# Unit-matrix turns between the first matmuls, and two roundings placed earlier in the first cell

## What was changed

Four things are changed. In the first projection (slots, cell 0) four turns of the unit matrix are issued ahead of each of the matmuls kt = 1, 2 and 3. ScalarE rounds piece 3 of the weights, the first value and gate piece, ahead of the slots' exponentials. ScalarE rounds batch 1 of x ahead of the exponentials of cell 0's softmax, where it did so behind them. VectorE writes the low parts of batch 1 in two halves: two ahead of cell 0's softmax and two behind the second copy of the kept values, where all four stood ahead of that copy. Batches 2 and 3 stay where they were.

```diff
--- before.py
+++ after.py
@@ -599,10 +599,12 @@
                 slots_high(act)
                 values_high(act, cell, 0)
             values_high(act, cell, 1)
+            if first(cell):
+                x_high(act, 1)
             act.wait_ge(ok_less_top, cell.count(1, 1))
             flat = ok[:].rearrange("p c h m -> p (c h m)")
             nc.scalar.activation(flat, flat, ACT.Exp).then_inc(exp_done, 1)
-            if cell.b < B - 1:
+            if 0 < cell.b < B - 1:
                 x_high(act, cell.b + 1)
             if last:
                 car.prep_high(act, 0, PREP[0])
@@ -649,8 +651,8 @@
             x_high(act, 0)
             split_high(act, 0, 1, None)
             split_high(act, 0, 2, None)
+            split_high(act, 0, 3, None)
             slots_scalar(act, Cell(None, 0))
-            split_high(act, 0, 3, None)
             queries_scalar(act, Cell(None, 0))
             split_high(act, 0, 4, None)
             split_high(act, 0, 5, None)
@@ -753,8 +755,8 @@
                                                in1=part(i, 0).bitcast(F32), op0=ALU.mult,
                                                op1=ALU.subtract).then_inc(wo_lo_done, 1)
 
-        def x_low(dve, b):
-            for kt in range(KT):
+        def x_low(dve, b, parts=range(KT)):
+            for kt in parts:
                 dve.wait_ge(xt_hi_done, b * KT + kt + 1)
                 nc.vector.tensor_tensor(xt_lo[b][:, kt, :], acc[:, b * CH + kt, :],
                                         xt_hi[b][:, kt, :].bitcast(F32), ALU.subtract).then_inc(xt_lo_done, 1)
@@ -785,6 +787,8 @@
 
             flat = ok[:].rearrange("p c h m -> p (c h m)")
             groups = ok[:].rearrange("p c h m -> p (c h) m")
+            if first(cell):
+                x_low(dve, 1, (0, 1))
             dve.wait_ge(ok_summed, cell.count(1, 1))
             dve.wait_ge(rz_tok_done, cell.count(1, 1))
             nc.vector.tensor_tensor(flat, OB[:], rz_tok[:].rearrange("p c n -> p (c n)"),
@@ -817,8 +821,10 @@
             for c in range(CH - 1):
                 if c > 0 or not first(cell):
                     keep_values(c)
-                if c == 0 and cell.b < B - 1:
+                if c == 0 and 0 < cell.b < B - 1:
                     x_low(dve, cell.b + 1)
+                if c == 1 and first(cell):
+                    x_low(dve, 1, (2, 3))
                 if c == 0 and cell.b == CELLS - 2:
 
                     dve.wait_ge(added, CH * (CELLS - B + 1))
@@ -901,7 +907,7 @@
                 last = nc.tensor.matmul(out_, ll, rh, start=False, stop=(k == n - 1))
             return last if done is None else last.then_inc(done, 1)
 
-        def feature_proj(pe, m, i, done):
+        def feature_proj(pe, m, i, done, between=None):
 
             bk, before = p_turn(m.shifted(-1), "sqk"[i])
             wait_read(pe, p_read, before)
@@ -909,6 +915,8 @@
             if first(m):
                 pe.wait_ge(w_hi_done, i + 1)
                 for kt in range(KT):
+                    if between is not None and kt > 0:
+                        between(4)
                     if i == 0:
                         pe.wait_ge(xt_hi_done, kt + 1)
                     nc.tensor.matmul(PB[bk][:], wsqk_hi[:, i, kt, :], xt_hi[b][:, kt, :], start=(kt == 0), stop=False)
@@ -1098,7 +1106,7 @@
 
             m = Cell(None, 0)
             keep_warm(16)
-            feature_proj(pe, m, 0, s_proj)
+            feature_proj(pe, m, 0, s_proj, keep_warm)
             feature_proj(pe, m, 1, q_proj)
             feature_proj(pe, m, 2, k_proj)
             scores_ahead(pe, m)
```

## What the kernel has to compute

```python
q, k, v, s = heads(x @ Wq), heads(x @ Wk), heads(x @ Wv), clip(heads(x @ Ws), -32, 32)
z = cumlogsumexp(s, axis=2)                      # over the tokens
g = exp(concat([z[:, :, :1], z[:, :, :-1]], 2) - z)
p = exp(s - z)
# first scan: hk = hk * g_t + k_t p_t ; ok_t = q_t hk     (q scaled by DK ** -0.5)
# second scan: hv = hv * g_t + p_t v_t ; ov_t = softmax(ok_t) hv
o = ov * rsqrt(mean(ov ** 2, -1) + 1e-5) * g_norm
x = layernorm(x + (o * silu(x @ Wg)) @ Wo)
h = relu(x @ W1 + b1); alpha = softmax(h @ W2 + b2)
x = layernorm(x + sum_k alpha_k * (U_k @ (V_k @ x)))
```

## Baseline

| | |
|---|---|
| median of 3 runs | 1333.09 us (1331.21 to 1334.08) |
| profiled execution | 1334.07 us, span 1332.3 us |
| TensorE matmuls busy | 1320.4 us (99%) |
| TensorE weight loads busy | 1136.6 us (85%) |
| VectorE, ScalarE, GpSimd busy | 813.7, 473.2, 275.7 us |
| share of TensorE in the chain that ended last | 97% |
| DMA | 35.92 MB, mean 27 GB/s |
| granted TensorE clock, mean | 1.0 |

### Its profile

One profiled execution on the slowest core, in us unless ns is written; L12 is line 12 of the kernel. 1 busy time (PEld: TensorE's weight loads), 2 busy tenths in 40 slices (PEclk: granted clock), 3 DMA queues, 4 the chain that ended last, 5 costly groups with the idle time before them and its releaser, 6 DMA issues.

```text
span 1332.3 us, 20219 instructions
## 1 busy us (share of the span) xinstructions
PE 1320.4 (99%) x8096; PEld 1136.6 (85%) x8096; DVE 813.7 (61%) x1559; ACT 473.2 (36%) x1391; POOL 275.7 (21%) x254
## 2 busy tenths in 40 slices
PE   8999999999999999999999999999999999999998
PEld 7888888888888888888888888888888888888886
DVE  4766666555666665566665566666556657656754
ACT  4434332343333433333334333333333333432221
POOL 3112311131112310231114111221123112122211
PEclk9999999999999999999999999999999999999999
DMA  6002100010000100010001000010000210000010
GB/s 228 34 32 69 44 10 8 1 48 9 17 1 24 33 17 0 21 37 16 1 1 48 9 17 1 24 33 17 1 25 25 64 33 1 1 0 32 21 44 32
DMA packets 37468, 35.92 MB, mean 27 GB/s; under 512 B 7680, under 2 KB 28160, under 8 KB 37376
## 3 DMA queue, kind: packets, MB, share of 16 engines
q1 hardware_dynamic: 37376, 34.64, 8.5%
HBM read 30.43 MB, written 4.19 MB: 26 GB/s over the span
## 4 chain that ended last, share of the span: by engine, by line
PE 97%; DVE 1%; DMA 1%; ACT 0%; POOL 0%; issue 0%; SPq 0%; POOLq 0%
PE p L899 19%; PE p L901 19%; PE p L900 19%; PE t L948 5%; PE s L973 3%; PE o L1087 3%; PE xb L1042 2%; PE o L1023 2%; PE o L1021 2%; PE p L973 2%; PE t L1087 2%; PE s L1359 2%; PE s L1361 2%; PE s L1360 2%; PE xb L995 2%; PE o L1020 2%
## 5 line engine op out<-in xcount | busy, mean ns | idle before, releaser
L899 PE MATMUL p<-wvg_hi,xt_hi 128*128 128x512 f32 x512 | 206.0, 402 | 0.6 <-POOL wvg_lo L469 0.6
L900 PE MATMUL p<-wvg_lo,xt_hi 128*128 128x512 f32 x512 | 199.8, 390 | 0.0
L901 PE MATMUL p<-wvg_hi,xt_lo 128*128 128x512 f32 x512 | 199.8, 390 | 0.0
L546 ACT ACTIVATE v_tok<-p 128x256 f32<-128x256 f32 x128 | 49.6, 387 | 314.0 <-PE p L901 314.0
L708 DVE SCALAR_TENSOR_TENSOR gate<-th,p 128x256 f32<-128x256 f32 x128 | 53.9, 421 | 160.8 <-ACT th L550 157.2
L899 PE MATMUL p<-xt_hi,wsqk_hi 128*128 128x512 f32 x372 | 145.1, 390 | 0.0
L900 PE MATMUL p<-xt_lo,wsqk_hi 128*128 128x512 f32 x372 | 145.1, 390 | 0.0
L495 POOL TENSOR_TENSOR orstd<-ovar,minus_half 128x8 f32<-128x8 f32 x32 | 52.4, 1637 | 446.6 <-DVE ovar L853 446.6
L901 PE MATMUL p<-xt_hi,wsqk_lo 128*128 128x512 f32 x372 | 144.7, 389 | 0.0
L486 POOL TENSOR_TENSOR v_lo<-v_tok,v_hi 128x256 fp32r<-128x256 f32 x96 | 83.7, 887 | 200.5 <-ACT v_hi L555 200.5
L901 PEld LDWEIGHTS p<-wvg_hi,xt_lo 128*128 128x128 f32 x512 | 96.1, 188 | 21.3
(11 more groups left out here) (225 smaller groups left out, 2835.2 us busy)
## 6 DMA issues: line engine op xcount, KB each, us to landing
raw<-in_L_attn_Wv SPq DMA_DIRECT2D x32, 128.0 KB, 2.4
raw<-in_L_attn_Wg SPq DMA_DIRECT2D x32, 128.0 KB, 2.8
raw<-in_L_attn_Wo SPq DMA_DIRECT2D x16, 256.0 KB, 2.9
acc<-in_L_attn_hidden_states SPq DMA_DIRECT2D x4, 1024.0 KB, 5.6
out<-acc SPq DMA_DIRECT2D x16, 256.0 KB, 2.0
acc<-in_turned SPq DMA_DIRECT2D x3, 1024.0 KB, 8.0
raw<-in_L_attn_Ws SPq DMA_DIRECT2D x8, 256.0 KB, 2.8
raw<-in_L_attn_Wq SPq DMA_DIRECT2D x8, 256.0 KB, 2.8
```

Source lines behind the costliest of these rows:

```text
L546: nc.scalar.activation(v_tok[:, c, :], PB[bk][:, 0:VW], ACT.Copy).then_inc(v_done, 1)
L899: nc.tensor.matmul(out_, lh, rh, start=(k == 0), stop=False)
L900: nc.tensor.matmul(out_, lh, rl, start=False, stop=False)
L901: last = nc.tensor.matmul(out_, ll, rh, start=False, stop=(k == n - 1))
```

## Timing with the edit

New time over old: 0.9978, so close to no change.

The changed kernel took 1329.32 us (median of 16 runs, 1328.78 to 1331.30); the kernel before, beside it, 1332.89 us (16 runs, 1330.65 to 1334.08). The ratio is 0.9978, with a 95% interval of 0.9971 to 0.9984. The medians lie 3.57 us apart, the ratio makes 0.0022 x 1333 = 2.9 us. The profiled execution of the changed kernel took 1331.3 us, the slowest of its 16; that of the kernel before, 1334.08 us, is also the slowest of its 16. Their spans lie 2.7 us apart.

The account below looks back on a forecast made before the run. TensorE, busy 99% of the span, was taken to bound the kernel; 2.4 us from the opening and 0.8 us from batch 1, together 3.2 us, gave 1329.9 us, from 1328.0 to 1332.4.

Parts of the forecast that it names:

- The sum: Whole change: 2.4 us from the opening's two parts and 0.8 us from batch 1, together 3.2 us.
- That all of an early gain reaches the end: TensorE's chain, before about 50 us: time cut from the opening should reach the end nearly whole.
- The opening, 2.4 us for turns and value piece: Start of the kernel: token pass should start near 20 us instead of 22.30 us, 2.4 us gained for both parts.
- 1.5 us net for the rate: First passes: half-rate work of about five microseconds shrinks to half, minus 2.5 us, less some 1.0 us delay by turns.
- the wait of 0.65 us: Ahead of the token pass: TensorE waits 0.65 us for the last value and gate piece's low part, released at 22.30 us.
- The full rate at 8 to 9 us instead of 14 us: First passes: unbroken work from the turns brings the full matmul rate at 8 to 9 us, not 14 us.
- reads full: Opening: granted clock reads full, yet four 512-column matmuls take 1.91 us early, 1.07 us later, so about half rate.
- The ring turns 3 us sooner: Value and gate weights: rounding the first piece ahead of the exponentials turns the ring of three buffers some 3 us sooner.
- The cost of the turns: First passes: four turns cost about 0.9 us; the last two groups delay the passes by some 1.0 us.
- Batch 1, 0.8 us: Around cell 0's softmax: 1.36 us wait for kept values shortened, next pass still needs all four low pieces; 0.8 us gained.
- That the softmax starts a little later: Cell 0's softmax: starts perhaps 0.2 us later, in TensorE's shadow.
- The way to the other side: Opening and batch 1: no sooner full rate, turns' cost stays, rounding waits for its transfer; 1335 us, chance of slower 0.04.

## Looking back

### Why the prediction was right, and which of its terms were mis-sized

**The time and its direction were right.** The forecast was 1329.9 us (1328.0 to 1332.4), reached by taking 3.2 us off the measured start; the kernel took 1329.32 us. The chance of 0.58 went to a gain of over 0.2%; the measured 0.22% lies just there, and its interval (0.16% to 0.29%) reaches to both sides of the bound.

**The main cause.** No single part made the gain. Three stretches of TensorE's own chain before 38 us became shorter, and all of it reached the end, as TensorE is busy 99% of the span. With batch 1 of x left where it was, the other two parts (turns, and the first value and gate piece of the weights rounded earlier) had a ratio of 0.9987; with all three it was 0.9978: batch 1 is worth 1.2 us by that, and 1.4 less 0.1 us in its stage of the traces, the wait of 1.36 us for the copy of the kept values. With only the turns left out the ratio was 0.9987 as well, so the turns are worth 1.2 us; with the twelve turns ahead of the first matmul the kernel was 1.36 us faster than without them, by the medians of the same rounds. Their gain is a full rate that comes sooner and isn't lost again: in one trace each, by the records of the granted clock it was there from 5.9, 6.0, 7.6 and 10.4 us up to the last microseconds of the span in the four kernels with the twelve extra turns, and from 10.9, 11.0, 12.9 and 13.8 us in the four without. The timed runs fit that, by their mean granted clock. A mean that rounds to 0.998 or less needs over 0.0015 x 1331 / 0.5 = 4.0 us recorded at half (an estimate). The end of the span gives 0.7 to 3.8 us of that in the eight traces, and the one traced run that lost the rate, from 9.4 to 12.9 us, has 0.998, the seven others 0.999 or 1.0. 0.998 or less stands in 13 of 33 runs of the three changed kernels without these turns and in 14 of the 33 of the kernel before beside the first two of them, and in none of 49 with them. Where in those 27 runs the half-rate time lay, a mean doesn't show. Rounding the value piece first removes 0.7 us, the wait for the last low part of the weights; this is read from the traces alone, as the times can't tell so small a part. 1.3 + 1.2 + 0.7 = 3.2 us, against 2.9 us by the ratio and 3.6 us by the medians.

**The sum came nearer than its terms, and that is luck.** The opening was put at 2.4 us and gave 1.7 to 1.9 us; batch 1 was put at 0.8 us and gave 1.2 to 1.3 us. The two errors nearly cancel.

**That all of an early gain reaches the end: right.** From the token projections of cell 1 to the end of the span every one of eight traces (the two kernels and six with parts of the change) has 1278.1 to 1278.3 us.

**The opening, 2.4 us for turns and value piece: too large.** The two alone gave 1.7 us by their ratio (interval 0.5 to 2.9 us), and 1.2 + 0.7 = 1.9 us as two terms. The forecast's own terms, 1.5 us net for the rate and the wait of 0.65 us, make 2.15 us; the rest up to 2.4 us has no row behind it. The profiled executions show 1.50 us, 22.30 to 20.80 us, with the first piece of x 0.56 us later; both are the slowest of their 16. Two steps in it were off:

- *The full rate at 8 to 9 us instead of 14 us.* The 8 to 9 us were an estimate of the forecast, with no row behind them, and there is no one such moment. In one execution each the full rate came at 13.8 us in the kernel before, at 10.9 and 11.0 us in two others without turns among the passes, and at 10.4, 7.6 and 6.0 us in the three with turns among the passes. These are the times at which the traces' records of the granted clock begin. Where matmuls run back to back across such a time, their own starts show it too. In the kernel before, those of 512 columns start 427 ns apart up to 13.4 us and about 230 ns apart from 13.84 us; with batch 1 alone 427 ns up to 10.8 and about 230 ns from 11.13 us; with both roundings and no turns 427 ns up to 10.8 and about 230 ns from 11.10 us. With all twelve turns at the front the turns start 213 ns apart up to 5.90 us and 109 ns apart from 6.02 us. In the changed kernel four turns at 9.45 us start 0.21 us apart, and the low-part matmuls from 10.58 us 0.23 us; with turns and value piece four turns start 0.21 us apart at 5.84 us and 0.11 us apart at 7.70 us, and with the turns alone they are 0.11 us apart at 6.41 us already. Ahead of its first record the profile prints 1.00: for 10 to 11 us it prints 1.00 in the kernel before and 0.50 with the value piece alone, and both have four matmuls there, where the full rate has six (15 to 16 us). So the forecast's "reads full" was no measurement of the early stretch, and its reading of the durations was right. With the value piece alone the record begins at 6.0 us, a matmul at 7.91 us took 0.50 us, and the rate was half again from 9.4 to 12.9 us (granted clock 0.50, matmuls 427 ns apart), behind idle stretches of 1.94, 0.19 and 0.23 us. In the traced execution of the change the full rate came later than forecast; from the spans of its 16 runs its queries' matmuls started at 10.4 us in the median (an estimate), two microseconds sooner than in that trace, so its usual execution very likely has the full rate sooner too. The two levels, from start to start of back-to-back matmuls of 512 columns, are 427 and 227 ns: in the kernel before four half-rate ones take 10.89 - 9.18 = 1.71 us and four full-rate ones 15.91 - 15.00 = 0.91 us. The moment of the rise also differs where nothing in the opening does: the kernel before and the one with batch 1 alone have the same instructions there, and theirs rose at 13.8 and 11.0 us. Each of the eight traces has its first sixteen turns at the half rate: they start 213 ns apart from the second on, and take 3.67 or 3.68 us in the seven where they stand by themselves.
- *The ring turns 3 us sooner.* The first piece's low part was done at 12.99 us, not 16.54, which is 3.55 us sooner, but the last one at 20.53 us, not 22.15, only 1.62 us sooner. ScalarE still rounded pieces 4 and 5 behind the queries' copy, at 15.84 us, and GpSimd waited for them. The timeline of all engines of the changed kernel, 0 to 50 us:

```profile
11.70 1.29 POOL L469 TENSOR_TENSOR wvg_lo<-raw,wvg_hi 128x512 fp32r<-128x512 f32 x1
...
15.35 0.60 ACT L536 ACTIVATE q_t<-p 128x512 f32<-128x512 f32 x1 [1.36 <-PE p L929]
15.84 1.15 ACT L520 ACTIVATE wvg_hi<-raw 128x512 fp32r<-128x512 f32 x2
...
16.54 2.51 POOL L469 TENSOR_TENSOR wvg_lo<-raw,wvg_hi 128x512 fp32r<-128x512 f32 x2 [3.56 <-ACT wvg_hi L520]
...
19.26 1.27 POOL L469 TENSOR_TENSOR wvg_lo<-raw,wvg_hi 128x512 fp32r<-128x512 f32 x1 [0.21 <-ACT wvg_hi L520]
```

and of the kernel before:

```profile
14.79 1.75 POOL L469 TENSOR_TENSOR wvg_lo<-raw,wvg_hi 128x512 fp32r<-128x512 f32 x1 [2.77 <-ACT wvg_hi L520]
...
20.88 1.27 POOL L469 TENSOR_TENSOR wvg_lo<-raw,wvg_hi 128x512 fp32r<-128x512 f32 x1 [1.06 <-ACT wvg_hi L520]
```

It was enough, since the end of the scores and turns, not the ring, then set the start of the token pass.

**The cost of the turns.** Four at the half rate took 1.05 us in the changed kernel, 0.60 us at the full one (with the turns alone, at 6.41 us). The forecast took 0.9 us for each group of four and a delay of 1.0 us; in the changed kernel the fourth matmul started at 10.16 us, 3.83 us behind the first, against some 2.8 us before (7.16 and two steps of about 0.7 us behind 5.77): 1.0 us.

**Batch 1, 0.8 us: mis-sized, its stage gained 1.4 us.** The forecast had the next pass wait for the last two low parts. They ended at 36.27 + 1.29 = 37.56 us, and the pass started at 37.70 us, 0.21 us behind the last of the running sums of values that TensorE had to do in any case; before, that step was 0.12 us (40.49 to 40.61 us). The forecast priced those two parts as a new wait of 0.6 us; they took 1.29 us behind the copy and were done nearly as TensorE came to need them, so the wait was about 0.1 us. With batch 1 alone it was 0.1 us too. That the softmax starts a little later was right: it starts at 30.45 us, 9.65 us behind the start of the token projections, where before it was 9.50 us.

**The way to the other side** (no sooner full rate, the turns' cost stays, batch 1 waits for its transfer) had 1335 us. Of it only the turns' own cost came, and it was more than paid back. ScalarE started on batch 1 at 28.07 us, directly behind its work before, with no wait for the transfer.

### What to carry to other kernels

In a chain that one engine fills, look for the few waits in its opening: here each was worth nearly its whole length, and parts that act in different stretches added up. Read such small parts from the stretch that they act on, as the difference of two marks in each trace; whole times that waver by 3 us from run to run need more than eleven runs for a part of 0.7 us (their intervals are 1.2 us to each side). A single trace can be an unusual execution of its kernel: set its time beside all the others before two traces are compared. If TensorE's first inputs come in with gaps, try idle work that is ready: with twelve more turns the full rate came at 5.9 to 10.4 us here, in four traces, and without them for good at 10.9 to 13.8 us, in four others, and the twelve were worth 1.2 to 1.4 us. They did so among the passes (ratio 0.9978) and ahead of them (0.9977); such work must not take more from the passes than the rate gives back.

### What the runs showed of the hardware

- One kernel's opening is not one thing: the half rate first ended, by the records of the granted clock, anywhere from 5.9 to 13.8 us in eight executions, one of each kernel (at 13.8 and 11.0 us in the two whose openings have the same instructions), and the first piece of x was rounded from 4.43 us on in one and from 5.55 us on in another. The kernel before ranges over 3.4 us in 16 runs. With turns and both roundings 13 of 16 runs lie within 0.8 us (1328.78 to 1329.55 us); with the turns alone it still ranges over 3.1 us, so the turns by themselves don't steady it.
- With the value piece alone the rate was lost in the opening of the traced run: its record of the granted clock begins, at 1.00, at 6.0 us (one matmul at 7.91 us took 0.50 us), has 0.50 from 9.4 to 12.9 us (matmuls of 512 columns 427 ns apart, 1.91 us for four) and 1.00 again behind that (1.09 us for four). The idle stretches before the fall were 1.94, 0.19 and 0.23 us. With the turns at the front a gap of 1.23 us and one of 0.19 us, behind 28 turns, did not lose it (1.09 us for four at 9.77 us). What took it away is not shown.
- The mean granted clock of a run counts the end of the span too. The last 0.7 to 3.8 us of the span, with no matmul in them, have 0.50 in each of the eight traces: with both roundings and no turns it was 3.8 us, and that run, which never lost the rate in its opening, prints 0.999; the one that lost it for 3.4 us, with 1.2 us at the end, prints 0.998. None of the 49 timed runs with the twelve extra turns is below 0.999; 13 of 33 of the kernels with only the roundings are, and 14 of 33 of the kernel before.
- A granted clock of 1.00 is not always a measurement. In these eight traces its records begin at 5.9 to 13.8 us, where the half rate first ends (with the turns alone and with the value piece alone TensorE was idle just then). Ahead of that the profile prints 1.00, also where four 512-column matmuls took 1.91 us (at 9.18 us in the kernel before), and there the durations tell the level. Behind the first record it agrees with them: 0.50 where four took 1.91 us, at 9.84 us with the value piece alone.
